# Graph attention on one core: another order of VectorE's accumulations and of two TensorE steps in the edge loop

**Profiler page.** The page is one execution under the profiler, slowest core; times in us unless marked ns, Lnnn a source line. Parts: engine busy times, 40 slices in busy tenths (PEclk is TensorE's granted clock), DMA queues, the critical chain, the costliest instruction groups (busy, mean ns, idle before and its releaser), DMA issues. The chain is left out here.

```text
span 1919.4 us, 47668 instructions
## 1 busy us (share of the span) xinstructions
PE 1699.0 (89%) x10610; PEld 1245.4 (65%) x10610; DVE 1674.4 (87%) x3245; ACT 964.7 (50%) x2351; POOL 1167.1 (61%) x1253
## 2 busy tenths in 40 slices
PE   7968999898999899898998899898825999999997
PEld 5865555555555555555555555565513999999997
DVE  5578999999999999999999999999964788888886
ACT  5554445555555545555455545555431556555554
POOL 3157667776776776776776776776422455555554
PEclk9988999999999999999999999999965999999999
DMA  8727667777777777777777777777573111111110
GB/s 276 234 66 208 186 189 192 194 195 194 192 194 194 195 191 194 194 195 194 192 194 193 194 192 194 193 193 195 142 205 86 35 47 49 43 46 49 45 44 25
DMA packets 145167, 299.07 MB, mean 156 GB/s; under 512 B 39713, under 2 KB 77326, under 8 KB 145133
## 3 DMA queue, kind: packets, MB, share of 16 engines
q0 software_dynamic: 71920, 238.95, 45.3%
q1 hardware_dynamic: 70789, 57.92, 10.2%
q10 hardware_dynamic: 2424, 1.79, 0.3%
HBM read 266.96 MB, written 31.62 MB: 156 GB/s over the span
## 5 line engine op out<-in xcount | busy, mean ns | idle before, releaser
L609 POOL DMA_INDIRECT b_kv<-d_kv,b_idx x880 | 882.2, 1003 | 367.5 <-issue 253.8
L783 PE MATMUL b_o_ps<-b_xw,b_sum_w 128*128 128x264 f32 x1760 | 543.0, 412 | 123.0 <-DVE b_xw L969 61.5
L783 PEld LDWEIGHTS b_o_ps<-b_xw,b_sum_w 128*128 128x128 f32 x1760 | 281.5, 189 | 286.7 <-ACT b_lanes L877 237.3
L877 ACT ACTIVATE b_lanes<-b_o_ps 32x264 f32<-32x264 f32 x880 | 291.4, 376 | 271.6 <-DVE t_acc L980 263.5
L980 DVE TENSOR_TENSOR t_acc<-t_acc,b_o_ps 128x264 f32 x880 | 370.4, 421 | 59.2 <-DVE t_acc L980 26.0
L727 PE MATMUL b_q_ps<-q_parts,b_pick_t 128*128 x2640 | 350.8, 277 | 2.5 <-DVE b_prod L932 2.4
L932 DVE TENSOR_TENSOR b_prod<-b_kv,b_q_ps 128x512 f32<-128x512 f32 x440 | 286.4, 672 | 13.2 <-DMA b_kv<-d_kv,b_idx 9.1
L727 PEld LDWEIGHTS b_q_ps<-q_parts,b_pick_t 128*128 128x128 bf16 x2640 | 243.0, 99 | 68.9 <-issue 4.0
L941 DVE TENSOR_REDUCE b_score<-b_prod 128x32 f32<-128x1024 f32 x220 | 268.4, 1220 | 10.6 <-PE b_turn_ps L770 1.3
L969 DVE TENSOR_TENSOR b_xw<-b_kv,b_prob 128x1056 f32<-128x1056 f32 x220 | 275.0, 1250 | 0.0
L848 ACT ACTIVATE b_pick_t<-b_hot_ps,b_one 128x512 bf16<-128x512 f32 x220 | 151.2, 687 | 109.4 <-PE b_hot_ps L747 106.8
(11 more groups left out here) (217 smaller groups left out, 2164.7 us busy)
## 6 DMA issues: line engine op xcount, KB each, us to landing
b_kv<-d_kv,b_idx POOLq DMA_INDIRECT x880
d_kv<-a_kvst SPq DMA_DIRECT2D x48, 260.0 KB, 4.4
n_t_in<-d_t SPq DMA_DIRECT2D x50, 128.9 KB
n_x_in<-in_x SPq DMA_DIRECT2D x50, 125.0 KB
out<-n_res SPq DMA_DIRECT2D x50, 125.0 KB
d_t<-t_acc SPq DMA_DIRECT2D x1, 5775.0 KB
a_raw<-in_xT SPq DMA_DIRECT2D x9, 640.0 KB, 6.3
b_lanes<-d_nq SPq DMA_DIRECT2D x111, 32.2 KB
```

What stands on the lines that cost most here:

```text
L609: nc.gpsimd.indirect_dma_start(out=kv[:, q * BLK + j, :], out_offset=None, in_=dram["kv"], in_offset=bass.IndirectOffsetOnAxis(ap=idx[:, q ...
L783: nc.tensor.matmul(o_ps[j % 4][:, 0:XC], sum_w[:, j * P:(j + 1) * P], xw[:, j, :], start=True, stop=True).then_inc(sum_made, 1)
L877: nc.scalar.activation(lanes[96:P, j, :], o_ps[j % 4][96:P, 0:XC], ACT.Copy).then_inc(cut_copied, 1)
```

**Timings so far.**

- median of 3 runs: 1920.34 us (1919.92 to 1924.74)
- profiled execution, span in the trace: 1921.11 us, 1919.4 us
- 300 to 1300 us: VectorE, TensorE busy: 948.6 us, 902.0 us
- 300 to 1300 us: ScalarE, GpSimd busy: 512.0 us, 706.5 us
- 300 to 1300 us: granted TensorE clock, DMA share: 1.00, 0.71
- from one block to the next (same activation at 700.06 and 711.43): 11.37 us

**Computes.**

```python
Q, K, V = (h @ W).reshape(n, 8, 32)            # for Wq, Wk, Wv
score = einsum('ehd,ehd->eh', K[src], Q[dst]) / sqrt(32) + edge_bias
m = segment_max(score, dst)
ex = exp(score - m[dst])
attn = ex / segment_sum(ex, dst)[dst]
out = segment_sum(attn[:, :, None] * V[src], dst).reshape(n, 256) @ Wp + bp
h1 = layer_norm(h + out, ln1_g, ln1_b)
y = layer_norm(h1 + gelu(h1 @ W1 + b1) @ W2 + b2, ln2_g, ln2_b)
result = layernorm(x + y)
```

**Change tried.** On VectorE, `accumulate(0)` moves ahead of `reduce(b + 1, 1)`, `accumulate(1)` ahead of `weigh(1)`, `accumulate(4)` and `accumulate(5)` ahead of the two `multiply(b + 2, ...)`, and `reduce(b + 2, 0)` goes between `accumulate(6)` and `accumulate(7)`. On TensorE, `hot_mod(..., 0, ...)` goes ahead of `turn_score`. No instruction is added or left out.

```diff
--- before.py
+++ after.py
@@ -795,8 +795,8 @@
                     pick_q(b + 2, q2, 0, ahead[0:2])
                 sums(b, 2, more)
                 if more:
+                    hot_mod(t1, q1, 0, n + (1 if more2 else 0))
                     turn_score(b + 1, t1, q1)
-                    hot_mod(t1, q1, 0, n + (1 if more2 else 0))
                 if more2:
                     pick_q(b + 2, q2, 1, ahead[2:4])
                 sums(b, 4, more)
@@ -989,26 +989,27 @@
                 tile = nc.values_load_multi_w_load_instructions(
                     tiles[0:1, q, :], engines=[DVE], min_val=0, max_val=T_TILES - 1,
                     skip_runtime_bounds_check_because="a count of at most T_TILES - 1 comparisons")[1]
+                accumulate(0)
                 if more:
                     reduce(b + 1, 1)
-                accumulate(0)
+                accumulate(1)
                 weigh(1)
-                accumulate(1)
                 accumulate(2)
                 if more:
                     scan_forward(b + 1, t1, q1)
                 accumulate(3)
                 if more:
                     scan_back(b + 1, q1, True)
+                accumulate(4)
                 if more2:
                     multiply(b + 2, t2, q2, 0)
-                accumulate(4)
+                accumulate(5)
                 if more2:
                     multiply(b + 2, t2, q2, 1)
-                for j in range(5, BLK):
-                    accumulate(j)
+                accumulate(6)
                 if more2:
                     reduce(b + 2, 0)
+                accumulate(7)
 
             for h in range(2):
                 for pair in (2 * h, 2 * h + 1):
```

**Forecast.** The prediction took a second chain through differences and reduction to bound the loop as tightly as VectorE. +0.33 - 0.25 = +0.08 us per block, times 110 = +9 us, gave 1929 us, range 1906 to 1944 us.

**After the run.** Change in run time: +1.2%.

The changed kernel takes 1943.66 us (median, 1942.33 to 1947.13) against 1920.13 us before (four runs of each; 1920.34 us was the median of the first three): 23.5 us more, ratio 1.0122 with a 95% interval of 1.0109 to 1.0135. It is slower by 1.2%, which is small but clear of the noise.

The account below looks back on a forecast made before the run.

Parts of the forecast that it names:

- What bounds the loop: Edge loop: VectorE busy 948.6 of 1000 us, but a second chain, differences to reduction of block b+2, is just as tight.
- Parting the accumulations gives nothing: VectorE: three accumulations directly behind another cost 0.8 us per block, 87 us if VectorE alone bound; almost none should arrive.
- The eighth accumulation added between the reduction and the weighing: Second chain: the eighth accumulation, now behind the reduction, comes between differences and the next block's weighing, +0.33 us per block.
- The sixth sum comes sooner: TensorE: sixth sum waits 0.39 us for a cut copy; ScalarE's earlier one-hot activation gives back 0.15 to 0.4 us.
- The interval, +0.08 us: Edge loop, per block: +0.33 for the eighth accumulation less 0.25 for the sixth sum, +0.08 us.
- Times 110 = +9 us: Whole edge loop: the +0.08 us per block times 110 blocks gives +9 us, 1920 to 1929 us.
- The range, 1906 to 1944 us: Whole kernel: bounds of the forecast time, from -0.13 to +0.22 us per block.
- the bound of 0.22 us: Edge loop: the upper bound of the change per block, +0.22 us, for 1944 us.
- The other side: Sixth sum and one-hot rows move up the full 0.4 us, chain 0.1 us shorter, 1909 us; chance of faster 0.25.

**Why the prediction had the direction and missed the size.**

The main cause of the 23.5 us is a longer interval of the blocks, that is, the median distance from the exponential of one block to that of the next. It costs time in two ways. It is 11.47 instead of 11.38 us, 9.8 us over 109 intervals; and in the changed kernel 22 blocks instead of 3 meet a fall of TensorE's clock to half and are at least 0.5 us longer than the median ("long blocks" in what follows), 11.7 us more. The remaining 2.0 us lie ahead of the first exponential, where the other kernels' traces differ by as much. The interval is longer because the first reduction of block b+2 was moved ahead of the eighth accumulation. With that reduction put back alone the interval was 11.13 us and the kernel took 1916.15 us; with it moved alone in the kernel before, 11.72 us and 1980.24 us. That long blocks come without any of the new orders, the kernel before shows with nothing but a memset of VectorE added: 11.44 us, 25 long blocks, 1949.73 us.

Point by point:

- **What bounds the loop: right.** The prediction held that VectorE, though 95% busy, is matched by a second chain: differences, reduction, weighing, and round by the sums and ScalarE's copies back to the differences. In the changed kernel VectorE sits idle for 0.96 to 1.12 us (300 to 1300 us) ahead of the first reduction of each block, released by the differences' last product. The prediction had said 1.2 us.
- **Parting the accumulations gives nothing: right for this kernel.** The prediction put the price of an accumulation directly behind another at 0.25 to 0.29 us, 0.8 us per block. The trace of the kernel before has it a little lower: two of the three stand 0.14 us behind the end of the one before and the eighth 0.21 us, where independent work would overlap by 0.08 us, so 0.22 to 0.29 us, 0.7 us per block. The idle time ahead of the accumulations fell from 59.2 to 13.9 us, and none of it arrived: with VectorE's whole new order and TensorE's old one the interval was 11.72 us, the same as with the early reduction alone. Whether parting helps once the chain is shorter was not tried by itself. The Trainium skill, "VectorE: DVE Perf Modes", section "The DRAIN you can't avoid", reports that a semaphore after each of eight chained copies costs nothing extra. Here an accumulation that waits for the one before it stands 0.14 to 0.21 us behind its end, while independent ones overlap by 0.08 us; for this kernel the measurement decides.
- **The eighth accumulation added between the reduction and the weighing, +0.33 us: right.** The distance from reduction to weighing went from 1.14 to 1.47 us.
- **The sixth sum comes sooner, -0.15 to -0.4 us, taken as -0.25: right.** Counted from the weighing, ScalarE's one-hot activation came 0.24 us sooner (7.14 instead of 7.38 us), and the interval grew by 0.25 us when TensorE's order alone was put back (11.47 to 11.72 us).
- **The interval, +0.08 us: right in size;** it was +0.09 us.
- **"Times 110 = +9 us": this step failed.** It added the change of one undisturbed block 110 times. The term that was mis-sized is the time lost at the half clock, put at nothing without a reason and measured at +11.7 us. The stretch from 300 to 1300 us had a granted clock of 1.00 before, and the sum left it there. It did not stay: without products added there were 3 long blocks at 11.38 us, 7 at 11.39, 25 at 11.44, 22 at 11.47, 31 at 11.49, 30 and 32 at 11.72, and 23 at 11.13. The changed kernel's 0.97 in the same stretch is what those blocks leave.
- **The range, 1906 to 1944 us: met by luck.** 1943.66 us lies at its very end. The prediction's terms give at most 0.33 - 0.15 = 0.18 us per block, 1940 us; the bound of 0.22 us went beyond them without a reason, and none of it stood for the clock, which took half of the loss.
- **The other side, 1909 us by a chain that is 0.1 us shorter: not what happened.** A chain shorter still, 11.13 us, gave 1916.15 us, since 24.4 us went into 23 long blocks. Intervals alone would have given 1893 us.

**What to carry to other kernels.**

When two chains are equally tight, look at what an instruction's new place adds between the release of the one and the start of the next round: an accumulation of 0.33 us cost nothing in VectorE's idle time and 0.34 us per block one place later. In a loop of short blocks take the time from the sum of all of them and not from one block times their number: list the distances of one instruction over the whole loop, and look for those at another clock. A variant that differs by some hundredths of a microsecond per block can win or lose 20 us by the clock alone, so judge an order by its undisturbed interval as well as by its time, and test a suspected cause with a pure delay before blaming the order.

**What the runs showed of the hardware that was not expected.**

TensorE's granted clock falls to 0.50 for some 3.4 us with no long wait ahead of it: between 300 and 1300 us the products of the changed kernel never stand idle for more than 0.98 us, and TensorE is busy for 890 of 1000 us. With the reduction put back the longest idle time was 0.57 us and there were 22 falls in the loop, with three products added 0.32 us and 33. Which blocks are hit depends on where they lie in time. In one kernel, with products added that kept TensorE busy for 962 of 1000 us, not one block was long up to 655 us, and from there on every second one (12.51 and 11.39 us by turns), though the instructions of each are the same. The place within a block is always the same: of the 213 falls in the loops of all ten traced kernels 211 begin between 0.12 us ahead of the start of an exponential and 0.46 us behind it, and the other two lie in the last block. The exponential starts when the differences are ready, so a stretch of small products stands ahead of each fall (8 and 64 rows in the differences, then one-hot products of 5 rows). The Trainium skill, "TensorE: Matmul & The Clock Gate", section "What's actually happening", says that the gate's window of observation is free-running and doesn't start anew with the kernel. By that, the interval of a loop and the gate drift against each other and only some blocks are met; the runs here agree in that a pure delay changes the number from 3 to 25, and in that the same kernel took 1940.35 us once, at a mean clock of 0.955 instead of some 0.967. What exactly the gate wants to see in that stretch is not settled by these runs, nor why the added products made the interval 0.08 us shorter.
